# A feed-forward, attention, feed-forward block on eight cores: twelve slots of probabilities, selection matmuls, w1 in quarters

### What is the reference?

```python
x = x + 0.5 * ffn(layernorm(x))          # x: (4, 1024, 256) float32
x = x + attn(layernorm(x))
x = x + 0.5 * ffn(layernorm(x))

# ffn: gelu(x @ proj1.T + b1) @ proj2.T + b2, hidden size 1024
# attn, 16 heads of 16: q, k = concat(x @ W_sem.T, rope(x @ W_geo.T)) per head
scores = where(causal, einsum('bhqd,bhkd->bhqk', q, k) * 0.25, -big)
out = einsum('bhqk,bhkd->bhqd', softmax(scores), v)
return out.reshape(B, S, 256) @ Wo.T
```

### What does the change do?

The ring of probabilities grows from 8 to 12 slots; the four new ones lie over the transposed rows `xt`. w1 is loaded and split in four quarters of columns, in turn with the tokens, instead of two halves of rows. Fourteen matmuls of the identity with itself run first on TensorE. The last stage's numerators and denominators do not go through DRAM: two matmuls with a selection matrix (`pick`) put them onto partitions 64 to 127 of a PSUM bank, and the division and split of these is done in two halves of 128 columns (`tail`), while the lower 64 rows, which come through DRAM as before, are divided by themselves (`low_rows`). The lists of all engines change their order. The diff, cut to its core (the lists of TensorE and VectorE only where the text needs them):

```diff
+W1 = 4
+WARM = 14
-GELU_RING, PROBS_RING = 3, 8
+GELU_RING, PROBS_RING = 3, 12
 "pe":
-    ... scores 39, sums 37-39, scores 40-41, project 0, scores 42, sums 40, scores 43,
-    project 1, scores 44-45, sums 41-43, scores 46-47, sums 44-47, transpose 8, up 2 0-6, project 2-3, up 2 7,
-    down 2 0 0-1, transpose 9, down 2 1 0-1, up 3 0-7, down 3 0 0-1, down 3 1 0-1
+    ... scores 38-39, sums 37-39, scores 40-41,
+    project 0-1, scores 42-43, sums 40-42, scores 44-45, sums 43, transpose 8, scores 46-47, sums 44-47, up 2 0,
+    select, up 2 1-2, project 2-3, up 2 3-7, down 2 0 0-1, transpose 9, down 2 1 0-1, up 3 0-7, down 3 0 0-1,
+    down 3 1 0-1
 "dve":
-    stats 0-1, norm 0, split_w1 0 0, norm 1, transpose 0-1, split_w1 0 1, split_w1 1 0-1, stats 2-3, norm 2-3, ...
-    ... maxima 7 0-13, attention 0 0-1, project 0, attention 1 0, project 1, stats 8,
-    norm 8, transpose 8, up 2 1-2, attention 1 1, up 2 3-5, project 2-3, stats 9, up 2 6-7, norm 9, transpose 9, ...
+    stats 0-1, norm 0-1, split_w1 0, transpose 0-1, stats 2, split_w1 1-2, stats 3, norm 2, up 0 1, split_w1 3, ...
+    ... maxima 7 0-7, attention 0 0, maxima 7 8-13, attention 0 1, attention 1 0,
+    project 0-1, stats 8, norm 8, transpose 8, low_rows, tail 0-1, up 2 1, project 2-3, up 2 2, stats 9, up 2 3-7,
+    norm 9, transpose 9, ...
...
+        behind_xt = sb("behind_xt", [P, NCH * 2, GH, QH])
         probs = [behind_h[:, n // 2 % 2, GH * (n % 2):GH * (n % 2 + 1), cols]
-                 for cols in (slice(QH, CH), slice(0, QH)) for n in range(PROBS_RING // 2)]
-        shapes = [(1, HID), (1, HID), (MT // 2, D), (MT // 2, D), (KT, 4 * P), (KT, D), (KT, D)]
+                 for cols in (slice(QH, CH), slice(0, QH)) for n in range(4)]
+        probs = [behind_xt[:, n] for n in range(2)] + probs + [behind_xt[:, n] for n in range(2, 4)]
+        shapes = [(KT, HID // W1)] * W1 + [(MT // 2, D), (MT // 2, D), (KT, 4 * P), (KT, D), (KT, D)]
...
             for e in range(TILES // 2):
                 sp.dma_start(x1[:, 2 * e:2 * e + 2], x_v[:, 2 * e:2 * e + 2]).then_inc(x_loaded[e], 16)
+                load_weight(sp, e)
                 if e == 1:
-                    for n in range(W1):
-                        load_weight(sp, n)
                     for dst, src in biases:
...
+            def low_rows():
+                low = slice(0, P // 2)
+                dve.wait_ge(o_loaded[NCH * KT - 1], 16 * 2)
+                nc.vector.reciprocal(den[low, 1, 1], den[low, 1, 1]).then_inc(low_rden, 1)
+                dve.wait_ge(low_rden, 1)
+                nc.vector.tensor_tensor(num[low, 1, 1], num[low, 1, 1], den[low, 1, 1], ALU.mult).then_inc(low_ready, 1)
+            def tail(half):
+                src, dst = tail_cols(half)
+                high = slice(P // 2, P)
+                dve.wait_ge(selected, 1)
+                nc.vector.reciprocal(den[high, 1, 1, src], select_ps(1)[:, src]).then_inc(tail_rden, 1)
+                dve.wait_ge(tail_rden, half + 1)
+                nc.vector.tensor_tensor(num[high, 1, 1, src], select_ps(0)[:, src], den[high, 1, 1, src], ALU.mult
+                                        ).then_inc(tail_ready, 1)
+                dve.wait_ge(att_hi, NCH * KT + half)
+                nc.vector.tensor_tensor(att[:, 1, 1, dst], num[:, 1, 1, src], att[:, 0, 1, dst].bitcast(F32), ALU.subtract
+                                        ).then_inc(att_lo[1], 1)
...
             def up(f, m):
-                if f == 0 and m % (MT // 2) == 0:
-                    pe.wait_ge(w1_lo, KT * (m // (MT // 2) + 1))
+                if f == 0 and m % (MT // W1) == 0:
+                    pe.wait_ge(w1_lo, m // (MT // W1) + 1)
...
+            def select():
+                pe.wait_ge(o_ready, len(STAGES))
+                pe.wait_ge(pick_ready, 1)
+                bank_free("select")
+                for w in range(2):
+                    last = nc.tensor.matmul(select_ps(w), pick[:, w], o_sb[:, (len(STAGES) - 1) % 2], start=True, stop=True)
+                last.then_inc(selected, 1)
...
             pe.wait_ge(consts, 3)
+            for n in range(WARM):
+                nc.tensor.matmul(pv_ps[:, n % 2, 0:P], ident[:], ident[:], start=True, stop=True)
```

More of the change, by code:

```diff
@@ L110 @@
     "pe": """
[L111 to L125, removed]
@@ L126 @@
-    scores 37-38, sums 34-36, scores 39, sums 37-39, scores 40-41, project 0, scores 42, sums 40, scores 43,
-    project 1, scores 44-45, sums 41-43, scores 46-47, sums 44-47, transpose 8, up 2 0-6, project 2-3, up 2 7,
-    down 2 0 0-1, transpose 9, down 2 1 0-1, up 3 0-7, down 3 0 0-1, down 3 1 0-1
+    transpose 0-1, spread_b2, up 0 0-2, transpose 2, up 0 3-4, transpose 3, up 0 5-7, down 0 0 0, up 1 0-2,
+    down 0 0 1, down 0 1 0-1, down 0 2 0-1, down 0 3 0-1, transpose 4, up 1 3-5, transpose 5, up 1 6-7, qkv 0 0-2,
@@ new lines @@
+    down 1 0 0-1, qkv 0 3, down 1 1 0-1, down 1 2 0-1, down 1 3 0-1, values 0 0-1, transpose 6-7, maxima 0 0-1,
+    qkv 1 0-1, values 1 0, qkv 1 2, maxima 0 2, values 1 1, maxima 0 3-5, qkv 1 3, max_rows 0, maxima 1 0-5,
+    maxima 2 0, scores 0, maxima 2 1-2, scores 1, maxima 2 3-5, sums 0, max_rows 1, maxima 3 0, scores 2,
+    maxima 3 1-3, scores 3, maxima 3 4, sums 1-3, max_rows 2, maxima 3 5, maxima 4 0-1, scores 4, maxima 4 2,
+    scores 5, maxima 4 3-4, scores 6, maxima 4 5, scores 7, maxima 4 6, scores 8, maxima 4 7-8, sums 4, max_rows 3,
@@ new lines @@
+    sums 5-7, maxima 4 9-10, scores 9, maxima 4 11, scores 10, maxima 4 12-13, scores 11, maxima 5 0, scores 12-13,
+    maxima 5 1-2, sums 8-9, max_rows 4, sums 10-11, maxima 5 3-4, scores 14-15, maxima 5 5-7, sums 12-15,
+    maxima 5 8, scores 16, maxima 5 9-10, scores 17, maxima 5 11, scores 18, maxima 5 12-13, scores 19,
+    maxima 6 0-1, scores 20, maxima 6 2, sums 16-18, max_rows 5, maxima 6 3-4, scores 21-22, maxima 6 5-7,
+    sums 19-20, scores 23, maxima 6 8, scores 24, maxima 6 9-10, scores 25, maxima 6 11-12, scores 26, maxima 6 13,
@@ new lines @@
+    sums 21-23, maxima 7 0-1, scores 27-28, maxima 7 2-4, scores 29, sums 24-25, max_rows 6, maxima 7 5-6,
+    scores 30-31, maxima 7 7-8, sums 26-31, scores 32, maxima 7 9-10, scores 33, maxima 7 11-12, scores 34,
+    maxima 7 13, scores 35, sums 32, scores 36-37, max_rows 7, sums 33-36, scores 38-39, sums 37-39, scores 40-41,
+    project 0-1, scores 42-43, sums 40-42, scores 44-45, sums 43, transpose 8, scores 46-47, sums 44-47, up 2 0,
+    select, up 2 1-2, project 2-3, up 2 3-7, down 2 0 0-1, transpose 9, down 2 1 0-1, up 3 0-7, down 3 0 0-1,
@@ L143 @@
+    up 0 4, weight 6, up 0 5-6, weight 7-8, up 0 7, up 1 0-2, transpose 4, up 1 3-4, transpose 5, up 1 5-7, qkv 0 0,
+    parts 0 0, qkv 0 1-2, parts 0 1-2, qkv 0 3, parts 0 3, values 0 0-1, transpose 6-7, qkv 1 0, parts 1 0,
     values 1 0, qkv 1 1-2, values 1 1, parts 1 1-2, qkv 1 3, max_rows 0, parts 1 3, scores 0-1, max_rows 1,
-    scores 2-3, sums 3, max_rows 2, scores 4-6, max_rows 3, scores 7-8, sums 7, scores 9-13, max_rows 4, sums 11,
-    scores 14-15, sums 15, scores 16-20, max_rows 5, scores 21-26, sums 23, scores 27-28, max_rows 6, scores 29-33,
@@ L146 @@
-    sums 31, scores 34-36, max_rows 7, attention 0 0, scores 37-39, attention 0 1, sums 39, scores 40-43,
-    attention 1 0, scores 44-47, sums 47, transpose 8, up 2 0-3, attention 1 1, up 2 4-7, transpose 9, up 3 0-7
+    scores 2-3, sums 3, max_rows 2, scores 4-8, max_rows 3, sums 7, scores 9-13, max_rows 4, sums 11, scores 14-15,
+    sums 15, scores 16-20, max_rows 5, scores 21-27, sums 23, scores 28-29, max_rows 6, scores 30-31, sums 31,
+    scores 32-36, max_rows 7, attention 0 0, scores 37-39, attention 0 1, sums 39, attention 1 0, scores 40-45,
@@ L148 @@
+    transpose 8, scores 46-47, sums 47, up 2 0, tail 0-1, up 2 1-7, transpose 9, up 3 0-7
     """,
     "pool": """
-    constants, norm 0-3, weight 2-6, mask_rows, base 0-2, norm 4-5, parts 0 0-3, norm 6, base 3, norm 7,
-    parts 1 0-2, split_max 0, parts 1 3, split_max 1, own_rows 0, split_max 2, own_rows 1, split_max 3-7,
-    attention 0 0-1, norm 8-9, base 8-9
+    constants, norm 0-3, weight 4-8, mask_rows, base 0, norm 4, base 1-3, norm 5, parts 0 0-3, norm 6-7,
+    parts 1 0-2, split_max 0, parts 1 3, split_max 1, own_rows 0-1, split_max 2-7, attention 0 0-1, norm 8, picks,
@@ L153 @@
+    base 8, norm 9, base 9
     """,
     "sp": """
[L155 to L159, removed]
+    keep 0 0 0-2, keep 0 1 0-2, keep 0 2 0-2, keep 0 3 0-2, load_keys 0 0, load_queries 0 0, load_keys 0 1-3,
@@ L160 @@
+    keep 1 0 0-2, load_queries 0 1, keep 1 1 0, load_queries 0 2, keep 1 1 1-2, keep 1 2 0-2, keep 1 3 0-2,
+    load_queries 0 3, load_keys 1 0, load_queries 1 0, sums 3, load_keys 1 1, gather 0, load_queries 1 1, sums 7,
+    load_keys 1 2, gather 1, sums 11, load_queries 1 2-3, sums 15, load_keys 1 3, sums 23, sums 31, gather 2-5,
+    sums 39, gather 6, store 0-1
     """,
@@ L187, in takes_turn @@
         return which[0] >= 2 and which[2] == 0
```

(52 more changed lines are left out.)

24 lines of the change are left out of this document (11 added, 13 removed).

### What did one profiled run look like?

One profiled execution on the slowest core, in us unless ns is written; L12 is line 12 of the kernel. 1 busy time (PEld: TensorE's weight loads), 2 busy tenths in 40 slices (PEclk: granted clock), 3 DMA queues, 4 the chain that ended last, 5 costly groups with the idle time before them and its releaser, 6 DMA issues.

```text
span 187.0 us, 3886 instructions; the slowest of 8 cores (183.2 to 187.0 us)
## 1 busy us (share of the span) xinstructions
PE 164.6 (88%) x1514; PEld 131.0 (70%) x1514; DVE 125.0 (67%) x238; ACT 98.3 (53%) x176; POOL 54.7 (29%) x105
## 2 busy tenths in 40 slices
PE   0249999999999996986999999999999996698993
PEld 0127888999889994873456777676766766598992
DVE  2368469334986656488989999979887452784340
ACT  3053899103974113261076575849587977541830
POOL 7503569891203451025344010101006120034000
PEclk9999999999999999798589999999999999999999
DMA  5799500291015769297563364600012002000101
GB/s 130 214 268 326 185 0 4 33 65 11 2 44 195 225 119 232 58 271 223 139 146 77 85 166 123 144 1 28 5 43 76 32 0 84 4 0 0 56 4 56
DMA packets 20956, 18.10 MB, mean 97 GB/s; under 512 B 2153, under 2 KB 20170, under 8 KB 20938
## 3 DMA queue, kind: packets, MB, share of 16 engines
q1 hardware_dynamic: 19634, 17.31, 33.2%
q0 software_dynamic: 1088, 0.49, 4.0%
q10 hardware_dynamic: 216, 0.05, 0.1%
HBM read 12.00 MB, written 6.29 MB: 98 GB/s over the span
## 4 chain that ended last, share of the span: by engine, by line
PE 59%; DVE 20%; DMA 6%; ACT 5%; POOL 4%; issue 3%; SPq 1%; DVEq 0%; ACTq 0%; POOLq 0%
PE ring L779 25%; PE ring L904 10%; PE bank L932 6%; PE bank L779 6%; PE pv_ps L951 6%; DMA stage<-in_w1t 4%; DVE den L755 3%; DVE res L720 2%; DVE xn L675 2%; DVE nmax L744 2%; PE ring L908 2%; DMA den<-o_d 2%; DVE res L735 2%; PE bank L935 2%; DVE stats L665 2%
## 5 line engine op out<-in xcount | busy, mean ns | idle before, releaser
L631 ACT ACTIVATE behind_h<-bank 128x1024 f32<-128x1024 f32 (+3 forms) x48 | 36.6, 809 | 10.4 <-PE bank L935 6.0
L779 PE MATMUL ring<-xt,w 128*128 128x512 f32 (+1 forms) x192 | 37.8, 354 | 2.3 <-DVE xt L686 1.4
L746 DVE TENSOR_REDUCE pmax<-ring 128x1 f32<-128x512 f32 (+1 forms) x56 | 34.9, 684 | 3.9 <-PE ring L904 3.2
L779 PEld LDWEIGHTS ring<-xt,w 128*128 128x128 f32 x192 | 30.7, 198 | 7.7 <-DVE xt L686 1.7
L904 PE MATMUL ring<-k_st,q_st 104*128 104x512 bf16 (+1 forms) x96 | 30.6, 371 | 1.9 <-issue 1.1
L691 DVE TENSOR_TENSOR h<-g,h 128x512 fp32r<-128x512 f32 (+1 forms) x32 | 21.5, 700 | 12.1 <-ACT h L576 12.0
L932 PE MATMUL bank<-q_st,k_st 107*128 107x256 bf16 (+3 forms) x192 | 27.0, 249 | 0.0
L586 ACT ACTIVATE g<-ring,b_sb 128x512 f32<-128x512 f32 (+1 forms) x32 | 18.6, 582 | 10.2 <-PE ring L779 8.3
L779 PE MATMUL bank<-w,h 128*128 128x256 f32 x192 | 23.1, 279 | 0.0
L779 PEld LDWEIGHTS bank<-w,h 128*128 128x128 f32 x192 | 23.0, 188 | 0.2
L932 PEld LDWEIGHTS bank<-q_st,k_st 107*128 107x128 bf16 x192 | 17.3, 99 | 6.3 <-ACT behind_h L631 1.6
(11 more groups left out here) (89 smaller groups left out, 223.3 us busy)
## 6 DMA issues: line engine op xcount, KB each, us to landing
k_st<-k_pairs_d SPq DMA_DIRECT2D x8, 384.0 KB, 5.2
k_pairs_d<-k_parts SPq DMA_DIRECT2D x4, 384.0 KB, 3.0
q_st<-q_pairs_d SPq DMA_DIRECT2D x8, 192.0 KB, 3.5
x<-in_x SPq DMA_DIRECT2D x4, 256.0 KB, 5.8
stage<-in_w1t SPq DMA_DIRECT2D x2, 512.0 KB, 7.8
stage<-in_w2t SPq DMA_DIRECT2D x2, 512.0 KB, 10.2
k_pairs_d<-k_parts SPq DMA_DIRECT2D x4, 256.0 KB, 2.5
o_d<-o_sb SPq DMA_DIRECT2D x8, 128.0 KB, 1.8
```

Of the source, the lines that this page charges most:

```text
L631: nc.scalar.activation(probs[u % PROBS_RING][:, :, 0:w], st_ps[u % 2][:, :, 0:w], ACT.Exp, scale=SCALE).then_inc(exp_done, 1)
L746: nc.vector.tensor_reduce(pmax[:, grp, hs, i - 2, piece], src, axis=AX.X, op=ALU.max).then_inc(max_done, 1)
L779: done = nc.tensor.matmul(out, w(pw), acts(pa), start=first and n == 0, stop=last and n == len(PASSES) - 1)
```

### How fast was the old version?

| | |
|---|---|
| time, median of 3 | 188.47 us (188.25 to 189.12) |
| profiled execution, its own time | 188.81 us |
| its span on the slowest core | 187.0 us (cores: 183.2 to 187.0) |
| TensorE matmul busy | 164.6 us, 88% |
| VectorE busy | 125.0 us, 67% |
| ScalarE busy | 98.3 us, 53% |
| GpSimd busy | 54.7 us, 29% |
| chain that ended last | PE 59%, DVE 20%, DMA 6%, ACT 5% |

### What did the forecast say?

The kernel was taken as bound, where the change acts, by chains at its two ends. Terms 3 + 1 + 1.8, about 6 us, less half a microsecond for new waits: 188.5 - 5.3 = 183.2 us, range 180 to 187 us.

### What happened to the run time?

Change in run time: +1.2%.

| | before | after |
|---|---|---|
| time, median of 19 runs each | 188.25 us | 191.62 us |
| ratio, 95% interval | | 1.012 (1.0089 to 1.015) |
| profiled execution, its own time | 188.81 us | 188.93 us |
| span on the slowest core | 187.0 us (core 7) | 187.1 us (core 4) |
| TensorE matmul busy | 164.6 us | 169.0 us |

The ratio leaves out executions in which one die ran at a lower granted clock than the other, and it is smaller than that of the medians for this reason. The profiled execution of after is the quickest of its 19, so its span hides the loss; the two traces must be compared piece by piece.

What follows compares the result with a forecast made beforehand.

Steps and rivals of the forecast that it cites:

- the start: First quarter of the work, waiting for w1: 3 us from an earlier first up-projection plus 1 us for the warming matmuls.
- w1 in quarters: First up-projection: a 256 KB quarter, one split and both normalizations first let it begin near 11 instead of 14.16 us, saving 3 us.
- the warming matmuls: Fourteen matmuls in idle time before the first up-projection, whose slow matmuls lose 2.6 us; only 1 us counted as saved.
- the new orders in the middle: Changed orders in the middle: half a microsecond held back from the gain for new waits.
- what is gained is handed on: From the first up-projection to 52 us: PE has no wait of weight, so the gain at the start carries through.
- The tail: Last stage to projection: selection, halved tail and earlier first projections save net 1.8 us; part of the 1.64 us wait stays.
- The selection: Last stage's sums: selection matmuls replace the DRAM trip of some 5 us by about 1 us of TensorE.
- The deeper ring: Between 100 and 138 us TensorE works with hardly a gap, so deeper slots for probabilities can give little.
- The strongest way to the other side: Stages from 70 to 100 us absorb the early start, selection stalls the tail 2 us: 190 us; chance of slower 0.04.

### Why was the prediction wrong?

The prediction was 183.2 us, faster by 5.3 us; the kernel became slower by 1.2 per cent, about 2.3 us (0.012 x 188.25). Two steps of it failed: the start was counted at 4 us (3 for w1 in quarters, 1 for the warming matmuls) and brought nothing that could be measured, and the new orders in the middle were counted at a loss of half a microsecond and cost some 2.7 us. The first is the larger part of the miss; the second is what made the kernel slower instead of merely no faster.

**The main cause** of the slowdown is the new order of SyncE's transfers in the middle. With two places of that one list put back, and everything else of the change kept, the ratio went from 1.012 to 0.998: 1.4 per cent, 2.7 us. The prediction had put half a microsecond for "new waits of the changed orders in the middle", without a row behind it; that term was too small by a factor of about five. SyncE computes nothing, and its list is not weighed anywhere in the prediction.

- *The first place, behind the sums of stage 0 (`sums 3`).* In the changed kernel the next group's keys (384 KB) go out ahead of its queries (192 KB), and a gather between them; before, the queries went first, and the gather came only behind the sums of stage 1. ScalarE sends the rows of maxima of stage 2 (6 KB) at the same moment. By the DMA packets in the traces, the last one of these rows ended 3.5 us after their issue, as the mean of eight cores, against 2.7 us before and 2.6 us with this place alone put back. The scores of stage 2 need them, and TensorE waited 0.8 us for them (before 0.1 us, with this place put back 0.1 us). So it is the order of SyncE's transfers that slows the rows down; whether by the keys ahead of the queries or by the gather is open, as the two were not moved apart. The Trainium skill, "DMA: Bandwidth & Descriptors", section "Issuing engines are not separate DMA queues", says that transfers started by different engines run on the same 16 DMA engines and interleave. By that rule, ScalarE's own queue does not shield its small transfer from SyncE's large ones; the trace agrees, by the 2.7 and 3.5 us.
- *The second place, the gather of stage 2.* It was moved from behind the sums of stage 2 to behind those of stage 5. That made a row of eight transfers, which SyncE issues one behind the other at 0.6 us each. The denominators of stages 4 and 5 come last in the row, ScalarE has the step that needs their division ahead of its exponentials, and its list is worked through in order: 0.78 us of standing still on core 4. TensorE waited 0.7 us for exponentials there as the mean of eight cores, before not at all. With this gather alone put back the row left the chain of waits on all eight cores and TensorE's wait fell to 0.4 us.

Alone, neither place gave a ratio clear of the changed kernel's: 1.0073 (1.0044 to 1.0102) with the first put back, 1.0085 (1.0048 to 1.0122) with the second, 1.012 (1.0089 to 1.015) with neither. Together they did, and by more than the two steps added, though the noise would allow for plain adding. The two waits that went are only 1.1 us (0.8 + 0.3) of the 2.7 us. A further part can be seen behind them: from the end of the last projection to the first down-projection of the second feed-forward block the changed kernel took 4.1 us, the kernel with both places put back 3.3 us (means of eight cores), as the granted clock fell in that stretch on five cores of the one and on none of the other. Why it falls with these waits was not isolated, so this part, some 0.8 us, is seen but not explained, and the rest is within the uncertainty of the ratios.

**The start** (3 us for w1 in quarters, 1 us for the warming matmuls) brought nothing measurable: with the old start put back the changed kernel took 1.0108 instead of 1.012. The first step was mis-sized: the first up-projection began at 12.4 instead of 14.2 us (means of eight cores), not 3 us earlier, as the second tokens now come behind a quarter of w1 and VectorE stood idle until they were there (at 8.17 us on core 4). What failed then is the sentence that what is gained is handed on, as there was "no wait of weight between there and 52 us": waits came into being with the change. On core 4, TensorE stood idle 0.72 us for a normalization before its transposition at 24.13 us (before, on core 7, the same one ran at 24.09 us without a wait), and the 18 matmuls after it began at 24.79 us, before at 24.68. As means of eight cores the lead was 0.7 us at the first down-projection and 0.2 us at the first scores for the maxima, at 72 us. Where the rest went between these two was not isolated.

**The warming matmuls** warmed what came within reach: four transposing matmuls took 0.66 us instead of 1.09. The up-projection that they were meant for ran mostly at a granted clock of 0.50 all the same, after TensorE had idled 3.18 us. In both kernels its matmuls start 427 ns apart at first and mostly 229 to 236 ns apart from 18.8 us on (core 4 of the changed kernel) or 228 to 236 ns apart from 19.45 us on (core 7 before); the first 18 took 370 ns each with the warming, 360 ns before, 351 ns in the changed kernel without it (means of eight cores). So the 1 us that was counted for them is not there; without them the ratio was 1.0151 (1.0074 to 1.0228), in which a gain or loss is not resolved. The Trainium skill, "TensorE: Matmul & The Clock Gate", section "What's actually happening", says that the gate sets the clock by how busy TensorE has been recently. By that rule, a warm-up that ends well ahead of the work is lost, and the windows agree: 0.73 from 10 to 14 us, 0.50 from 14 to 17 us.

**The tail** was right in kind, and its size fits within a wide interval: 1.8 us were counted, and putting the old tail back made the changed kernel 0.8 per cent slower (1.0203 against 1.012), about 1.6 us, give or take 1.3. From the first projection to TensorE's end, as means of eight cores, it took 37.5 us before and still 37.3 us in the changed kernel, but 35.8 us with SyncE's old list and 35.7 us with the two places put back: the new order in the middle hid the gain. The selection cost 1.08 us of TensorE, as estimated, and a wait of 1.96 us stayed ahead of the projection.

**The deeper ring** of probabilities did nothing, as was said: in neither order is a unit's score more than six ahead of the sums, so even eight slots are never full. With the old middle and eight slots the ratio was 0.9962, with the old middle of the computing engines and twelve slots but SyncE's new list 1.0099; the slots alone were not tried.

The strongest way to the other side had been given as the stages from 70 to 100 us absorbing the early start, and a 2 us stall by the selection, 190 us in all. The time came near that, but not in that way: the lead was down to 0.2 us at 72 us, ahead of those stages, the wait in the tail grew only from 1.64 to 1.96 us, and the middle lost time of its own. The terms add up only roughly: 1.4 per cent lost in SyncE's list and 0.8 won in the tail would give 1.006, and 1.012 was measured; each difference is uncertain by some 0.5 to 0.7 per cent. One cost of the other lists is seen: a wait of 0.4 us for exponentials stays on every core with both places put back, and the kernel before has none there.

### What carries over to other kernels?

When every engine works through a fixed list, read the list of the transfers as carefully as that of the engine that is full: here an engine with nothing to compute cost some 2.7 us, more than the 1.6 us that the new tail brought. Spread small gathers over the time in which their sources come into being, since their issue is serial, and ask of each large load which small transfer is on its way at that moment and who waits for it. A lead won at the start is worth what is left of it at the next stage that is bound by something else; check it there, before adding it up.

### What did the runs show of the hardware that was not expected?

- A gather of 64 KB keeps the engine that issues it busy for 0.59 us, longer than a load of keys of 384 KB (0.37 us). Eight gathers, the first of which took 1.10 us, occupied SyncE for 5.6 us (136.94 to 142.50 us on core 4 of the changed kernel), longer than the 2.37 us from the last issue to its landing.
- In the tail, the granted clock fell for a while on five of the eight cores of the changed kernel, six with the computing engines' old middle, but on one with SyncE's old list and on none with its two places put back, though TensorE was idle 1.9 to 2.0 us ahead of the last projections in all of them (one profiled execution of each). On core 4 of the changed kernel the windows show it as 0.92 and then 0.83, behind the 1.96 us of waiting (columns: stretch, busy TensorE, granted clock, DMA share, GB/s):

```profile
157.00:163.00 6.00, 4.04 (x29) 0.92 0.00 0
163.00:170.00 7.00, 7.00 (x54) 0.83 0.00 0
```

  Cores of the changed kernel with the fall took 4.1 to 4.8 us from the last projection to the first down-projection behind it, those without 3.2 to 3.4 us. The kernel with only the transfers around sums 3 put back kept the row of gathers and had the fall on one core, so what decides it stays open.
- The granted clock that the profile shows is no proof of speed at the very start. Before, on core 7, it reads 1.00 from 14 us on, but ten matmuls of 512 columns fill 4 us from 15 us on and ten fill 2 us from 19.5 us on; they start 427 ns apart and then 228 to 236 ns apart. On core 4 of the changed kernel, where the profile shows 0.50 from 14 to 17 us, they start 427 ns apart too. So for 5.3 of its 8.24 us that up-projection went at the pace of 1.2 GHz under a shown 1.00, and the 343 ns that its 24 matmuls took as the mean (8.24 us / 24) are a mixture of the two paces.
